# Step order of a three-layer attention kernel with experts: batches in pairs instead of layer by layer

**Trace summary.** One profiled execution on the slowest core, in us unless ns is written; L12 is line 12 of the kernel. 1 busy time (PEld: TensorE's weight loads), 2 busy tenths in 40 slices (PEclk: granted clock), 3 DMA queues, 4 the chain that ended last, 5 costly groups with the idle time before them and its releaser, 6 DMA issues.

```text
span 296.5 us, 5867 instructions; the slowest of 8 cores (286.2 to 296.5 us)
## 1 busy us (share of the span) xinstructions
PE 242.1 (82%) x1880; PEld 177.6 (60%) x1880; DVE 203.9 (69%) x548; ACT 151.4 (51%) x543; POOL 107.5 (36%) x155
## 2 busy tenths in 40 slices
PE   0568795799668487839977996999999999999994
PEld 0557563578547275415434654677676778888883
DVE  1352583897985966882751386577676899988886
ACT  2123985498856557744974676544445233222120
POOL 3342206786796776875883142000000010000000
PEclk9999999599986959986995899999999999999999
DMA  6979599814498575899997356512340000100001
GB/s 93 284 225 262 173 239 218 213 49 135 122 295 215 165 200 157 237 264 283 278 236 180 106 166 190 179 36 72 109 131 13 2 0 3 35 2 0 2 3 35
DMA packets 57629, 41.58 MB, mean 140 GB/s; under 512 B 2944, under 2 KB 56448, under 8 KB 57472
## 3 DMA queue, kind: packets, MB, share of 16 engines
q1 hardware_dynamic: 57168, 41.13, 50.3%
q10 hardware_dynamic: 432, 0.08, 0.1%
HBM read 25.47 MB, written 15.73 MB: 139 GB/s over the span
## 4 chain that ended last, share of the span: by engine, by line
PE 53%; DMA 18%; DVE 15%; issue 5%; SPq 4%; ACT 3%; POOL 1%; DVEq 0%; ACTq 0%
PE bank L831 12%; PE bank L852 11%; PE bank L684 9%; DMA rel_shifted<-rel_scratch 6%; PE bank L746 4%; PE bank L758 4%; DMA relative_weights<-in_relative_weights 3%; DMA ctxT<-in_ctxT 3%; DMA qk_scratch<-qk_parts 3%; PE bank L769 3%; DVE t L1170 2%; PE bank L748 2%; DMA qk_stack<-qk_scratch 2%; PE bank L784 2%; DVE qk_parts L1085 2%
## 5 line engine op out<-in xcount | busy, mean ns | idle before, releaser
L920 ACT ACTIVATE probs<-bank,neg_max 128x128 f32<-128x128 f32 x160 | 56.6, 370 | 22.1 <-DVE neg_max L1093 19.1
L1170 DVE SCALAR_TENSOR_TENSOR t<-bank,gate,t 128x256 f32<-128x256 f32 x124 | 53.2, 478 | 10.2 <-PE bank L852 8.0
L1093 DVE TENSOR_REDUCE neg_max<-bank 128x4 f32<-128x512 f32 x40 | 27.2, 686 | 26.0 <-PE bank L748 20.3
L972 ACT ACTIVATE hT_hi<-bank 128x512 f16<-128x512 f32 x32 | 19.2, 599 | 50.4 <-PE bank L852 36.3
L604 POOL TENSOR_TENSOR var<-mean_var,eps 128x1 f32<-128x1 f32 x28 | 7.2, 258 | 85.1 <-DVE mean_var L1008 84.7
L852 PE MATMUL bank<-vals_hi,hT_hi 128*128 128x256 f16 x128 | 35.0, 273 | 1.2 <-DVE t L1170 0.8
L852 PE MATMUL bank<-vals_hi,hT_lo 128*128 128x256 f16 x128 | 34.9, 273 | 0.0
L852 PE MATMUL bank<-vals_lo,hT_hi 128*128 128x256 f16 x128 | 34.9, 273 | 0.0
L920 ACT ACTIVATION_READ_ACCUMULATOR probs<-bank,neg_max 128x1 f32 x160 | 33.6, 210 | 0.0
L912 ACT ACTIVATE rel_rows<-bank 128x512 f32<-128x512 f32 x32 | 19.2, 599 | 17.7 <-DMA rel_scratch<-rel_rows 10.1
L758 PE MATMUL bank<-shape_constants,probs 128*128 128x128 f32 x160 | 27.5, 303 | 0.4 <-ACT probs L920 0.3
(11 more groups left out here) (132 smaller groups left out, 503.0 us busy)
## 6 DMA issues: line engine op xcount, KB each, us to landing
rel_scratch<-rel_rows SPq DMA_DIRECT2D x16, 512.0 KB, 4.0
qk_stack<-qk_scratch SPq DMA_DIRECT2D x12, 512.0 KB, 6.0
rel_shifted<-rel_scratch SPq DMA_DIRECT2D x16, 256.0 KB, 3.7
qk_scratch<-qk_parts SPq DMA_DIRECT2D x12, 256.0 KB, 2.7
qk_scratch<-qk_parts SPq DMA_DIRECT2D x24, 128.0 KB, 2.6
keys_staged<-in_keys SPq DMA_DIRECT2D x24, 128.0 KB, 4.3
vals_staged<-in_values SPq DMA_DIRECT2D x12, 256.0 KB, 5.2
cross_weights<-in_cross_weights SPq DMA_DIRECT2D x2, 512.0 KB, 9.8
```

Source lines behind the costliest of these rows:

```text
L920: ins = nc.scalar.activation(pr[:, k % 2, i, :], banks[score_bank(k)][:, i * S:(i + 1) * S], ACT.Exp, bias=nmax[:, k % 2, i:i + 1], accum_ ...
L1093: nc.vector.tensor_reduce(nmax[:, k % 2], banks[score_bank(k)][:].rearrange("p (h s) -> p h s", h=4), AX, ALU.max, negate=True).then_inc(m ...
L1170: nc.vector.scalar_tensor_tensor(acc[:, b], part, own, acc[:, b], ALU.mult, ALU.add).then_inc(y_added, 1)
```

**Starting point.**

- time, median of 2 runs: 301.14 us (297.74 to 304.54)
- profiled execution: its time, and the span of its slowest core: 298.38 us, 296.5 us
- PE, DVE, ACT, POOL busy in that span: 242.1, 203.9, 151.4, 107.5 us
- DMA: 41.58 MB, mean 140 GB/s

**Computes.**

```
# x: (32, 128, 256); each core has B = 4 batches
x = x + tanh(g_xattn[0]) * cross_attention(layernorm(x), ctx)             # 16 heads
x = x + tanh(g_ffn[0])   * ragged_attention(layernorm(x), slices)         # 8 heads, 4 slices of the width
x = x + tanh(g_xattn[1]) * layernorm(x) * decayed_running_sum(ctx * ctx)  # 0.9 per token
x = x + tanh(g_ffn[1])   * relative_block(layernorm(x))

def relative_block(src):
    a   = layernorm(src)
    att = softmax((q(a) @ k(a).T + shifted(q(a) @ positions.T)) * scale)  # 16 heads
    src = src + (att @ v(a)) @ wo
    x2  = layernorm(src)
    gate = the 4 largest of sigmoid(x2 @ sel_w), the rest 0                # 32 experts
    return src + sum_e gate[e] * relu(x2 @ keys[e]) @ values[e]
```

**Change tried.** The list of the steps is made in another order: for the pair of batches 0 and 1 all cross, ragged and relative steps, then the same for batches 2 and 3. `step(layer, b)` and all that is derived from it follows: `LATE` goes from 10 to 6, a step's previous layer is step `n - 2` instead of `n - 4`, and the entries of `HASTE`, which are indexed by `n`, fall on other steps. No operation is added or removed.

```diff
-SEQUENCE = [(layer, b) for layer in (CROSS, RAGGED, RELATIVE) for b in range(B)]
+SEQUENCE = [(layer, 2 * pair + i) for pair in range(B // 2) for layer in (CROSS, RAGGED, RELATIVE) for i in range(2)]
```

**Effect.**

| | before | after |
|---|---|---|
| median | 297.69 us (292.81 to 304.54, 10 runs) | 352.21 us (348.61 to 356.18, 11 runs) |
| profiled execution: time, span of slowest core | 298.38, 296.5 us | 356.18, 354.3 us |

What follows compares the result with a forecast made beforehand. It took attention, then the experts of batches 2 and 3, in series as the bound. Holes +52 and one bank +13, against 20 and 25 given back, sum to +20 us: 318 us, range 299 to 336.

Steps and rivals of the forecast that it cites:

- The end is the last attention step plus about 55 us: End of the kernel: attention and then the experts of batches 2 and 3 run in series, about 55 us after attention.
- Four holes of 12 to 15 us: At four layer boundaries, two batches instead of four hide a step's latency before its first scores; about +52 us.
- One PSUM bank for the second pair's cross and ragged units: On 12 units, maximum (0.69) and scores (0.4) no longer overlap with 2.3 us of exponentials; about +13 us.
- Emptier engines give back 20 us: Relative steps at 24 us rather than 29 give back 20; holes already there before give back 25.
- Relative steps 29 us apart: In the kernel before, the four relative results stand at 154.4 to 241.4 us, 29 us apart.

**Why the direction was right and the size wrong.**

The change made the kernel 55 us slower, from 297.7 to 352.2 us; the prediction said 20. The main cause, shown by two runs: in pair order a step's way from its normalisation through projection, split, store to DRAM and load back is no longer covered by steps of other batches. With scores made to read the queries and keys that the step two places earlier had stored, the pair order fell from 352.2 to 306.4 us and its attention ended at 241.4 instead of 301.5 us, while the same edit in the old order gave 300.3 us beside 298.9 unchanged. So some 46 of the 55 us are that exposed latency, together with the slower TensorE clock that came with it. Putting the cross steps of batches 2 and 3 between the dependent steps of the first pair gave 316.2 us, with no work taken out.

Point by point:

- **The end is the last attention step plus about 55 us.** Right: before, attention ended at 241.4 in a span of 296.5; after, at 301.5 in one of 354.3. The experts of batches 0 and 1 still ran beside attention, and having them done earlier was worth nothing.
- **Four holes of 12 to 15 us, one at each boundary between two layers, where scores wait for their step's store and load; together +52.** Right in mechanism, and near in size: taking the way ahead of the scores out moved the end of attention by 60 us, 6 to 8 of them paid for by a longer end of the span (61 us instead of 53), into which two projections had moved. In the trace of the kernel after, the chain that ended last shows the holes of the first pair's two ragged steps. Its columns are start, us, piece; L542 issues the store, L748 are the step's scores, and pieces in between are left out:

```profile
55.68 0.62 SPq L542
56.35 5.26 DMA qk_scratch<-qk_parts
61.62 7.03 DMA qk_stack<-qk_scratch
68.69 0.62 PE bank L748 x4
...
72.30 0.62 SPq L542
72.97 2.36 DMA qk_scratch<-qk_parts
75.39 6.66 DMA qk_stack<-qk_scratch
82.09 0.62 PE bank L748 x4
```

  From the issue of the store's last part to the first scores it is 13.0 us and 9.8 us, with no engine's work on the path.
- **One PSUM bank for the second pair's cross and ragged units, +13.** Not borne out in the time, and not refuted as a price. With two banks kept until those steps were through, and the experts of batches 0 and 1 started only after them, the four steps took 54 us instead of 64, but the last two relative steps 68 instead of 58, and the kernel 354.6 us, ratio 1.198 beside 1.188. How much of the 10 us is the bank and how much the experts stays open.
- **Emptier engines give back 20 us in the relative steps (24 us each instead of 29) and 25 in holes that the old order already had.** This is the step that failed, and it made +65 into +20. The first pair had four steps fewer ahead of it and still was through at 178.4 us, where the old order had ten steps done at 177.0. The four displaced steps then took 64 us that the old order had not shown at all, and the last two relative steps took 6 us less than before. So what can be seen as given back is about 6 us, not 45, and the loss at the end of attention was 60 instead of 20. Taken as a layer, the four relative steps gave nothing back: they took 142 us in all, where the old order had 111. Fewer steps in flight don't make a chain of dependent steps shorter: its pace is that of its latencies.
- **Relative steps 29 us apart.** That was worked out from the first and the last of four results (154.4 and 241.4). One by one, a microsecond earlier at the instruction before, they stood at 153.4, 177.0, 235.4 and 240.4, the last two 5 us apart. Steps don't come through at an even pace, and pricing one of them by 29 us, or by 24, had nothing in the trace to stand on.

Of the other explanations, the list of priorities that is indexed by step and fell on other steps is out (354.7 us with all of them zero). The collision of the loads of expert weights with the first pair's transfers is real and small: with twelve of sixteen chunks of weights not loaded the kernel took 345.7 us, 6 to 10 us of the loss. That may overlap with the 46, since faster transfers also shorten the exposed way.

Pair order with scores on earlier queries and keys still took 306.4 us against 299.6 before the change. The traces say where these 7 us lie: attention ended at 241.4 us in both, and the rest of the span took 61 us instead of 55, since two projections of queries and keys that no scores needed now ran behind attention. The old order with the same edit has this longer end too, but its attention ended 6 us earlier, at 235.6. So some 6 to 8 us of what pair order costs are not taken away by the edit, and no run shows their cause.

The Trainium skill, "DMA: Bandwidth & Descriptors", in its section "Rules for kernel authors", advises to issue a DMA early, compute, and wait on its semaphore late. The runs agree: the same transfers with the same bytes, and the projection and split ahead of them, cost 46 us where scores waited for them with too little other work between, and nothing that can be seen where enough stood between.

**What to carry to other kernels.**

Before making an order of work deeper and narrower, write down for each stage how many independent steps are in flight, and how long the way from a step's last result to the next layer's first work is. Here four steps taken out of a stretch bound by latency saved nothing there (178.4 against 177.0 us) and cost 64 us where they were put. And read the start of each instance, not the first and last of a group: an even pace between them is an assumption.

**What the runs showed of the hardware.**

The slower order also got a slower TensorE. Busy time of the same 1880 matmuls rose from 242.1 to 268.0 us, and the granted clock of the slowest core went from 0.935 to 0.841. The clock fell where TensorE waited. In windows of the kernel after (PE, PEld, DVE, ACT, POOL busy, granted clock, DMA share, GB/s), the second and third lie in the hole of the first ragged step, in which TensorE was busy 0.9 of 6 us:

```profile
50.00:53.00 3.00, 3.00 (x23) 2.86 (x22) 0.69 (x1) 1.73 (x6) 3.00 (x4) 1.00 0.18 62
56.00:59.00 3.00, 0.21 (x1) 0.00 (x0) 2.35 (x7) 0.59 (x2) 2.98 (x4) 0.80 0.79 195
59.00:62.00 3.00, 0.69 (x2) 0.29 (x2) 1.62 (x2) 0.65 (x3) 2.71 (x4) 0.50 0.93 220
111.00:116.00 5.00, 4.62 (x20) 3.74 (x20) 0.62 (x2) 1.96 (x4) 4.08 (x4) 0.52 0.58 184
```

Sixteen matmuls of a projection stand on the chain in the first and in the last of them: 1.78 us in the first, with the clock at 1.00, which is 2.4 GHz, and 3.71 us in the last, at 0.52, nearly all of it at 1.2 GHz:

```profile
50.82 1.78 PE bank L684 x16
...
111.98 3.71 PE bank L684 x16
```

Between 100 and 120 us TensorE was busy only 11.5 of 20 us, with gaps while it waited for other engines and transfers. The Trainium skill, "TensorE: Matmul & The Clock Gate", section "What's actually happening", says that the array's clock is halved when it idles and restored by activity; the trace agrees, with a clock of 0.50 after the idle stretch from 56 us on, and 3.71 against 1.78 us for the same work. With the scores on earlier queries and keys, in the same order, the clock of the slowest core was 0.927 again. So waits cost twice here, once as idle time and once as slower matmuls after it. How much of the 55 us the clock is, no run parted from the waits.
